# Which heads' score banks ScalarE fills with the mask, chosen by the key tile's work list

**Profiler page.** The page is one execution under the profiler, slowest core; times in us unless marked ns, Lnnn a source line. Parts: engine busy times, 40 slices in busy tenths (PEclk is TensorE's granted clock), DMA queues, the critical chain, the costliest instruction groups (busy, mean ns, idle before and its releaser), DMA issues.

```text
span 267.8 us, 3896 instructions; the slowest of 8 cores (260.6 to 267.8 us)
## 1 busy us (share of the span) xinstructions
PE 242.2 (90%) x1236; PEld 146.9 (55%) x1236; DVE 165.7 (62%) x366; ACT 144.6 (54%) x252; POOL 142.5 (53%) x111
## 2 busy tenths in 40 slices
PE   7599489999789989997999999999999799998995
PEld 7487278756355636632566565656535266522563
DVE  2772659467689965678767056914797579255044
ACT  1442451254656685656674758555864544597720
POOL 5446614006951793389267835874588437774100
PEclk9869869999999999997999999999999999999999
DMA  7869988300820286045005400369118101110004
GB/s 148 275 95 324 273 205 186 109 0 0 191 48 2 49 189 162 0 106 132 2 1 134 104 2 0 80 157 259 56 38 202 42 0 39 43 42 0 2 0 157
DMA packets 16676, 25.82 MB, mean 96 GB/s; under 512 B 3984, under 2 KB 4240, under 8 KB 16656
## 3 DMA queue, kind: packets, MB, share of 16 engines
q1 hardware_dynamic: 16592, 25.56, 37.8%
q10 hardware_dynamic: 64, 0.02, 0.0%
HBM read 10.75 MB, written 2.10 MB: 48 GB/s over the span
## 4 chain that ended last, share of the span: by engine, by line
PE 59%; SPq 10%; DVE 8%; issue 7%; ACT 5%; POOL 4%; DMA 4%; ACTq 0%; POOLq 0%; DVEq 0%
PE work L936 19%; PE value L1041 9%; PE score L1016 8%; PE max L990 8%; PE score L1015 6%; DVE max L769 3%; DMA res<-in_adj_dram 3%; SPq L393 3%; ACT probs L648 3%; SPq L411 3%; SPq L375 2%; DVE mask_q L759 2%; PE work L1050 2%; POOL prob_sum L523 2%; ACT score L654 1%
## 5 line engine op out<-in xcount | busy, mean ns | idle before, releaser
L769 DVE CUSTOM_DVE_ANT_0 max<-max,mask_q 128x512 f32<-128x512 f32 x128 | 87.0, 709 | 46.6 <-PE max L990 43.3
L648 ACT ACTIVATE probs<-score 128x512 f32<-128x512 f32 x128 | 73.3, 596 | 50.6 <-PE score L1016 46.1
L1016 PE MATMUL score<-stacks 98*128 98x512 f32 x128 | 67.6, 546 | 5.2 <-ACT score L654 5.2
L523 POOL TENSOR_TENSOR prob_sum<-prob_sum,probs 128x512 f32<-128x512 f32 x49 | 62.2, 1296 | 11.3 <-ACT probs L648 11.0
L516 POOL TENSOR_TENSOR prob_sum<-probs 128x512 f32<-128x512 f32 x28 | 36.3, 1317 | 49.5 <-ACT recip L606 24.8
L990 PE MATMUL max<-stacks 96*128 96x512 f32 x128 | 50.5, 411 | 0.5 <-DVE top L769 0.5
L1015 PE MATMUL score<-mask_k,identb 128*128 128x512 bf16 x96 | 37.4, 389 | 2.3 <-DMA stacks<-top_lo 1.3
L1041 PE MATMUL value<-probs,v_sb 128*32 128x512 f32 x256 | 34.9, 617 | 0.0
L990 PEld LDWEIGHTS max<-stacks 96*128 96x128 f32 x128 | 24.2, 192 | 15.2 <-DVE top L769 8.8
L1016 PEld LDWEIGHTS score<-stacks 98*128 98x128 f32 x128 | 25.3, 197 | 9.8 <-ACT probs L648 8.4
L1015 PEld LDWEIGHTS score<-mask_k,identb 128*128 128x128 bf16 x96 | 9.3, 97 | 33.8 <-issue 25.0
(11 more groups left out here) (143 smaller groups left out, 385.1 us busy)
## 6 DMA issues: line engine op xcount, KB each, us to landing
stacks<-parts SPq DMA_DIRECT2D x84, 128.0 KB, 2.3
x_sb<-in_x_dram SPq DMA_DIRECT2D x12, 256.0 KB, 5.1
stacks<-attn_hi SPq DMA_DIRECT2D x12, 128.0 KB, 2.4
probs<-in_L_gnn_Wq_dram SPq DMA_DIRECT2D x2, 512.0 KB, 7.9
probs<-in_L_gnn_Wk_dram SPq DMA_DIRECT2D x1, 1024.0 KB, 11.4
prob_sum<-in_L_gnn_Wv_dram SPq DMA_DIRECT2D x1, 1024.0 KB, 13.3
res<-in_adj_dram SPq DMA_DIRECT2D x4, 256.0 KB, 8.2
probs<-in_L_gnn_Wo_dram SPq DMA_DIRECT2D x1, 1024.0 KB, 12.1
```

The source lines that it names most:

```text
L523: pool.tensor_tensor(prob_sum[:, j, :], prob_sum[:, j, :], probs[:, s % 2, j, :], ALU.add).then_inc(add_done, 1)
L648: act.activation(probs[:, s % 2, j, :], score_bank[j % 2][:, :], ACT.Exp, scale=SCALE).then_inc(exp_done, 1)
L769: dve.tensor_tensor_reduce(scores[:, :], scores[:, :], mask_q[:, t, :], 1.0, NEG_MAX, ALU.add, ALU.max, top[:, j * T + t:j * T + t + 1]).t ...
L1016: pe.matmul(to[:, :], k_stack[0:3 * DH + 2, slot, j, s * P:(s + 1) * P], q_stack[0:3 * DH + 2, slot, j, :], start=False, stop=True, skip_g ...
```

**Old kernel.**

| | before |
|---|---|
| measured, median of 3 | 267.76 us |
| the profiled execution: its time, and span of its slowest core | 269.61 us, 267.8 us |
| TensorE busy (products) | 242.2 us (90%) |
| VectorE, ScalarE, GpSimd busy | 165.7, 144.6, 142.5 us |
| chain that ended last: PE, SP queue, DVE, issue, ACT, POOL, DMA | 59%, 10%, 8%, 7%, 5%, 4%, 4% |
| mean granted TensorE clock, core 0 | 0.967 |

**Reference program.**

```python
h = jnp.maximum(_layernorm(x, axis=-1), 0.0)
q, k, v = heads(h @ Wq + bq), heads(h @ Wk + bk), heads(h @ Wv + bv)
scores = jnp.einsum('bhqd,bhkd->bhqk', q, k) / sqrt(32)
scores = jnp.where(adj[:, None] == 0, -jnp.inf, scores)
attn = jax.nn.softmax(scores, axis=-1)
out = jnp.einsum('bhqk,bhkd->bhqd', attn, v)
return x + merge_heads(out) @ Wo + bo
```

**Change tried.** ScalarE's mask copy, for head 3 in every slot before, is now made for heads 2 and 3 in slots whose first item other than m and d exists and isn't an h, and for no head in the other slots and in the last group of the last batch. Where a head has no copy, TensorE makes the mask product. The counts that TensorE waits for follow.

```diff
-SEEDED = (3,)
+SEEDED_HEADS = (2, 3)
...
+def seeded_heads(items, last_group):
+    rest = [it for it in items if it[1] not in "md"]
+    return SEEDED_HEADS if rest and rest[0][1] != "h" and not last_group else ()
...
+        def seeded(b, g, s):
+            return seeded_heads(slot_items(b, g, s), (b, g) == (B - 1, G - 1))
+
+        def seeds_before(b, g, s):
+            return sum(len(seeded(*slot)) for slot in itertools.product(range(B), range(G), range(T)) if slot < (b, g, s))
...
                act.activation(probs[:, s % 2, j, :], score_bank[j % 2][:, :], ACT.Exp,
                               scale=SCALE).then_inc(exp_done, 1)
-                if j + 2 in SEEDED:
+                if j + 2 in seeded(b, g, s):
                     if g == 0:
                         act.wait_ge(mask_k_ready, b * T + (s + 1))
                     act.wait_ge(exp_done, u * SCORES + (s * HG + j + 1))
                     act.copy(score_bank[j % 2][:, :], mask_k[:, s, :]).then_inc(score_seeded, 1)
...
                 to = score_bank[j % 2]
-                if j in SEEDED:
-                    pe.wait_ge(score_seeded, (u * T + s) * len(SEEDED) + SEEDED.index(j) + 1)
+                heads = seeded(b, g, s)
+                if j in heads:
+                    pe.wait_ge(score_seeded, seeds_before(b, g, s) + heads.index(j) + 1)
                 else:
                     pe.matmul(to[:, :], identb[:, :], mask_k[:, s, :], start=True, stop=False)
                 pe.matmul(to[:, :], k_stack[0:3 * DH + 2, slot, j, s * P:(s + 1) * P],
                           q_stack[0:3 * DH + 2, slot, j, :], start=False, stop=True,
-                          skip_group_check=(j in SEEDED)).then_inc(score_full, 1)
+                          skip_group_check=(j in heads)).then_inc(score_full, 1)
```

More of the change, by code:

```diff
@@ L19 @@
+import itertools
 from contextlib import ExitStack
```

**Forecast.** TensorE was taken to set the pace of most attention groups. Gross gain 4.6 + 6.0 - 0.3 = 10.3 us, less a third (3.5 us), gave 267.8 - 6.8 = 261.0 us, range 257.8 to 264.9.

**After the run.** The kernel now needs 1.5% less time.

The changed kernel takes 263.88 us (median of four, 262.74 to 265.04) against 268.19 us for the kernel before in the same comparison; the ratio is 0.9847 with a 95% interval of 0.9806 to 0.9889. It is 4.3 us faster. Run again later beside other kernels it gave a ratio of 0.9865 (0.9778 to 0.9952). In those later comparisons some executions were disturbed; they are left out, and where too few remained for an interval only single times or tile times are given.

What follows compares the result with a forecast made beforehand.

Steps and rivals of the forecast that it cites:

- Mask products: Projection tiles: 20 mask products leave TensorE at 0.23 us each, 4.6 us gained.
- Tiles without a projection: Item-free tiles: head 3's score no longer waits for ScalarE's copy, some 0.75 us for each of 8 tiles, 6 us.
- one tile's 0.75 us: One item-free tile: with the mask product replacing the copy, head 3's score is done by 68.9 instead of near 69.67.
- took off a third: Whole kernel: 3.5 us of the 10.3 us gross gain swallowed where GpSimd's sums, VectorE and stack transfers hold the chain.
- the stretch named for them: Near 80 to 98 us, where the chain was said to lie on GpSimd's sums and swallow savings within tiles.
- its way to the other side: Second key tile: ScalarE feeds TensorE late, 0.6 us in each of 20 slots, 12 us lost; near 270 us.
- The rival: Third tiles, from the follow-ups: faster TensorE ran into VectorE's pace on the maxima, whatever ScalarE does; no chance given.
- The last group: Last group: four mask products of 0.23 us return to TensorE, 0.9 us, less perhaps one 0.6 us wait; 0.3 us lost.
- one wait of 0.6 us: Last group: perhaps one wait of 0.6 us got back against the 0.9 us paid for mask products.

**Why the prediction was right on the whole, and where it was off.**

The forecast was 261.0 us, 6.8 us less than before, within 257.8 to 264.9. Measured were 263.9 us, 4.3 us less. The direction held, and so did the two mechanisms: mask products leave TensorE, and its waits for ScalarE's copy go. The second was mis-sized, and the place where gain came back was partly a different one. A tile is written group.tile here, both counted from 0 and the groups over both batches: 2.3 is the last tile of group 2.

1. **What made the kernel faster.** TensorE's work sets the pace, and the change takes work and waits from it. Twenty tiles with a projection lose one 0.23 us mask product each. In eleven of them the median tile is shorter by just that, 0.19 to 0.28 us, and the twenty together by 3.2 us (136.15 to 132.98 us). In the tiles without one, TensorE no longer waits for a ScalarE copy (5.2 us of such waits before, 4.3 of them there and 1.0 in the last group, none after); those eight together are shorter by 2.3 us (44.08 to 41.76), of which the 1.05 us of tile 2.3 is the clock's (point 6). Each half was also run alone: with only the second, the time from the first score to the end fell by 4.0 us, with only the first by 2.6 us, with both by 5.2 us (213.45 to 208.3); part of the 4.0 and of the 5.2 is the clock.

2. **Mask products: forecast 4.6 us, found 3.2.** That a pipelined product costs 0.23 us and not its recorded 0.389 was right. In the Trainium skill, "TensorE: Matmul & The Clock Gate", section "Step-by-step: what each phase is for", a 512-column product at full clock is given 216 ns from start to start; this trace has 230 ns (12 projection products in 2.75 us), which is close.

3. **Tiles without a projection: forecast 6.0 us, found 2.3, and 1.3 without tile 2.3.** This is the term that was mis-sized. It took one tile's 0.75 us for all eight, as if TensorE's eight waits for the copy lay in these eight tiles. They lay in six of them and in two tiles of the last group. In 1.2 and 5.2 nothing waited for the copy: 1.2 got 0.45 us longer (0.24 us of it with the copies taken out and none added, which is the mask product put back), and 5.2 gave 0.02 us. Where there was a wait, the first such tile gave 0.58 us and the first tile of group 6 0.53 us. 2.2 gave 0.01 us, since VectorE's late maxima took the place of the wait (4.00 us with the reciprocal moved ahead, 4.51 without). At the ends of groups 0 and 1 only 0.15 and 0.41 us came. After group 0 the next group's first score waits for the maxima rows' landing in every kernel with the copies gone there, whatever the order on ScalarE (they land 0.12 us ahead of it on every core); at the end of group 1 the wait, there on most cores, was gone on all, and the tile 5.54 us instead of 5.76, once the reciprocal stood ahead of the second copy, so there it too was the order on ScalarE.

4. **Where the gain went.** The forecast took off a third for GpSimd's sums and for a long stretch of VectorE and transfers. The rows' landing is in that list and does cost. The sums swallowed nothing that shows: in the stretch named for them, group 1's first two tiles kept their full 0.23 to 0.25 us. The larger part the forecast had only as its way to the other side, and with another effect: it feared that ScalarE would feed TensorE late in the second key tile. ScalarE did become late there, but for VectorE. The extra copy pushes the reciprocal, VectorE's refinement starts 0.7 us later (4.07 to 4.79 us into group 4's second tile), the row maxima queue behind it, and TensorE stalls in the third tile for a bank that VectorE hasn't emptied. This is shown from both sides. With the reciprocal taken ahead of the second copy, everywhere but in one group, tiles 3.2, 4.2 and 6.2 went from 6.81, 6.72 and 6.66 to 6.44, 6.25 and 6.20 us, and the time from the first score fell by 1.7 us more (208.2 to 206.5); the ratio to the kernel before went from 0.9865 to 0.9763, with intervals that overlap. And a second copy added to the kernel before lengthened the same three tiles by 0.11, 0.45 and 0.32 us, though the whole time by no more than the measurement's uncertainty (ratio 1.0045, 0.9992 to 1.0097). The rival, that VectorE's pace alone set these tiles, falls with the move of the reciprocal for 3.2, 4.2 and 6.2, and for 2.2 too, which took 4.01 us when it was moved in every group. In 5.2 it is partly true: the copies' removal alone left it at 4.51 us, the move brought 4.2. One loss has another path: in 6.3, on about half of the cores, the second copy pushes the maxima rows themselves on ScalarE, and TensorE waits up to 1.5 us for their landing.

5. **The last group: forecast 0.3 us lost, found next to nothing.** Three tiles changed by -0.39, -0.27 and +0.24 us, and the final one by +0.25 us, 0.2 us gained in all. The forecast counted on one wait of 0.6 us to come back here; there were two, 0.40 and 0.58 us.

6. **A part that no term had: the clock.** In the profile before, five of eight cores had 3.4 us at a granted clock of 0.50, which is 1.2 GHz, in the last tile of group 2. The stretches view of core 0 (columns PE, PEld, DVE, ACT, POOL busy, then clock):

```profile
120.14:123.70 3.56, 1.94 (x9) 0.88 (x8) 2.46 (x5) 2.32 (x5) 3.56 (x4) 1.00 0.88 205
123.70:127.10 3.40, 3.40 (x12) 1.12 (x13) 2.98 (x3) 2.08 (x4) 3.20 (x3) 0.50 0.30 69
127.10:130.00 2.90, 2.90 (x14) 2.04 (x13) 1.89 (x4) 1.36 (x3) 1.96 (x2) 1.00 0.00 0
```

Ahead of the fall TensorE was busy for only 1.94 of 3.56 us, with waits for a maximum and for a copy. With the slow stretch this tile and the next take 14.0 to 14.1 us, without it 12.85, and 12.6 to 12.8 us after the change. So 1.2 us of the gain on such a core is the clock, and the change itself gives 0.3 us or less there. With copies in this tile the fall was seen on 5, 4 and 2 of eight cores in three kernels, without them in none of five profiles; in one of these, TensorE waited some 2 us in the next tile, and there the clock fell on three cores. That fewer waits keep the clock up is how I read this; it wasn't tried by itself, and three cores of the kernel before kept their clock with the same waits.

Left open: what set the end of group 5 (6.5 to 8.9 us over all cores and profiles), why the maxima rows land late in 6.3 on some cores only, and why the start-up was 2 us shorter in all the profiles but those of the kernel before and of the one with the doubled copy; it varies by up to 6 us between cores, and nothing of it was tried.

**What to carry to other kernels.**

Before moving work to an engine that looks idle, list what stands behind it in that engine's order: here a 0.6 us copy on a half-idle ScalarE was free for the consumer it served, and cost 1.7 us in the whole through a reciprocal that VectorE waited for. Put an operation that another engine's queue hangs on ahead of one that has slack. And don't take one tile's saving times the number of tiles. First list in which tiles the wait really occurs: here two of the eight had none. Then look in each for the wait that would end next (a bank, a transfer, a queue). Together that cut 6.0 us to 2.3, and to 1.3 without the tile where the clock changed.

**What the hardware showed that was not expected.**

A VectorE operation can be held for very long beside GpSimd. A mask conversion (int32 to bf16, 128 x 512, both in SBUF) took 0.41 us once GpSimd's row of operations had ended, 1.34 to 1.50 us beside GpSimd operations of 1.46 to 1.48 us, and 6.94 us beside GpSimd operations of 1.27 us, all in one place of the program. GpSimd worked without a gap in both of the latter cases, so its load is not what differs. The long form came on all eight cores with the reciprocal moved in every group (6.94 to 6.98 us), on two of eight with the move left out of this group, and on one of sixteen in the changed kernel's two profiles (6.3 us each). The Trainium skill, "SBUF — State Buffer", section "SBUF: two separate sides", states that VectorE in a two-port mode and GpSimd hold a shared pair of ports exclusively, each for a whole instruction, the other being blocked. The 1.5 us agree with one GpSimd operation waited for; the 6.94 us are the length of some five of them, so the wait can go beyond the instruction under way. That the conversion waited for these ports is not shown by itself.
